# An LSTM and Fourier kernel: operands of input 2 in a home of their own, input 3 rounded behind G's parts, one residual on VectorE

**Profile.** How to read it: one execution, slowest core, us unless ns; L and a number is a source line. 1 busy time by engine, 2 the same in 40 slices (tenths; PEclk the granted TensorE clock), 3 DMA queues, 4 the chain that set the end, 5 groups by cost and what they waited for, 6 DMA issues and landing times. The chain is left out here.

```text
span 217.3 us, 2820 instructions; the slowest of 8 cores (211.3 to 217.3 us)
## 1 busy us (share of the span) xinstructions
PE 205.2 (94%) x950; PEld 168.2 (77%) x950; DVE 152.2 (70%) x337; ACT 93.7 (43%) x155; POOL 36.5 (17%) x57
## 2 busy tenths in 40 slices
PE   7999989999999999999978999999999999999980
PEld 4688857888899899888846887788888888888870
DVE  4756569859975996988791599727980588246964
ACT  5686875835446303542512633165212542136051
POOL 5101000410101140000220015101420023001274
PEclk9999999999999999999999999999999999999998
DMA  5989999960141033331325024240225011210015
GB/s 135 180 251 242 316 317 268 359 227 12 48 64 33 3 92 106 140 100 40 105 54 175 13 84 111 101 142 0 88 104 152 0 50 48 94 54 0 0 49 192
DMA packets 19856, 24.71 MB, mean 114 GB/s; under 512 B 2041, under 2 KB 11001, under 8 KB 19586
## 3 DMA queue, kind: packets, MB, share of 16 engines
q1 hardware_dynamic: 19538, 24.13, 37.2%
q10 hardware_dynamic: 304, 0.41, 0.5%
HBM read 17.98 MB, written 6.55 MB: 113 GB/s over the span
## 5 line engine op out<-in xcount | busy, mean ns | idle before, releaser
L1428 POOL TENSOR_TENSOR x_rstd<-x_ve,minus_half 128x1 f32<-128x1 f32 x16 | 13.8, 862 | 38.0 <-DVE x_ve L1050 38.0
L1428 POOL TENSOR_TENSOR h_rstd<-h_ve,minus_half 128x1 f32<-128x1 f32 x8 | 5.7, 710 | 85.1 <-DVE h_ve L1050 85.1
L514 PE MATMUL psum<-w_hi,left_hi 128*128 128x512 f32 x60 | 16.9, 396 | 0.1
L859 ACT COPY psum<-bias_all 128x512 f32<-128x512 f32 x28 | 16.6, 592 | 0.7
L514 PE MATMUL psum<-w_hi,left_lo 128*128 128x512 f32 x60 | 16.5, 389 | 0.0
L514 PE MATMUL psum<-w_lo,left_hi 128*128 128x512 f32 x60 | 16.2, 390 | 0.0
L847 ACT ACTIVATE gate_c<-psum 128x512 f32<-128x512 f32 x8 | 4.8, 600 | 25.8 <-PE psum L514 25.8
L1093 DVE TENSOR_TENSOR left_lo<-xn,left_hi 128x512 fp32r<-128x512 f32 x5 | 3.4, 689 | 17.5 <-ACT left_hi L822 17.5
L514 PE MATMUL psum<-u_hi,left_hi 128*128 128x512 f32 x56 | 15.3, 389 | 0.0
L514 PE MATMUL psum<-u_hi,left_lo 128*128 128x512 f32 x56 | 15.3, 389 | 0.0
L514 PE MATMUL psum<-u_lo,left_hi 128*128 128x512 f32 x56 | 15.0, 389 | 0.0
(11 more groups left out here) (174 smaller groups left out, 515.5 us busy)
## 6 DMA issues: line engine op xcount, KB each, us to landing
w_lo_raw<-w SPq DMA_DIRECT2D x4, 512.0 KB, 10.9
u_lo_raw<-u SPq DMA_DIRECT2D x4, 512.0 KB, 16.5
stage<-spectrum SPq DMA_DIRECT2D x2, 1024.0 KB, 16.3
blocks_x<-xn SPq DMA_DIRECT2D x7, 256.0 KB, 2.0
x<-blocks_x SPq DMA_DIRECT2D x28, 64.0 KB, 2.0
blocks_x<-gate_f SPq DMA_DIRECT2D x5, 256.0 KB, 2.0
xn<-blocks_x SPq DMA_DIRECT2D x20, 64.0 KB, 2.1
blocks_h<-gate_io SPq DMA_DIRECT2D x5, 256.0 KB, 2.1
```

What stands on the lines that cost most here:

```text
L514: return pe.matmul(bank, left, right, start=False, stop=last, skip_group_check=True)
L859: act.copy(psum[:, bank_of(t, g), :], bias_all[:, g, :]).then_inc(seeded[bank_of(t, g)], 1)
L1428: pool.tensor_tensor(r[:, t, :], ve[:, t, :], minus_half[:], ALU.pow).then_inc(ready, 1)
```

**Timings so far.**

| what | value |
|---|---|
| time, median of 3 runs (lowest to highest) | 217.86 us (217.7 to 218.31) |
| profiled execution: own time, span of its slowest core (core 1) | 219.1 us, 217.3 us |
| spans of cores 0 to 7 | 212.1, 217.3, 214.1, 211.7, 213.6, 211.3, 217.2, 212.9 us |
| granted TensorE clock, by core | 0.991 to 0.997 of full speed |
| busy: TensorE, VectorE, ScalarE, GpSimd | 205.2 (94%), 152.2 (70%), 93.7 (43%), 36.5 us (17%) |
| one VectorE operation on two 128x512 float32 tiles (h_tile, mean of 8) | 691 ns |
| waits of TensorE on core 1: for left_lo of x or h, for left_hi, for the first blank tile | 1.9, 1.5, 1.5 us |
| waits of TensorE on cores 0 and 3 for left_hi or left_lo of h | none listed |
| rounding of x(3) starts, cores 0 to 7 | 61.45, 66.30, 64.75, 61.72, 63.84, 60.98, 65.96, 61.59 us |

**Computes.**

```python
def lstm(input_seq, w, u, bias):             # 8 steps, 1024 rows, 512 columns
    x_proj = jnp.einsum('sbi,ih->sbh', input_seq, w) + bias
    def step(carry, xp_t):
        h_prev, c_prev = carry
        g = xp_t + h_prev @ u                # gates I, F, O (sigmoid) and C (tanh), 512 columns each
        ...
        c = fg * c_prev + ig * c_cand
        h = og * jnp.tanh(c)
        return ((h, c), h)
    ...

def ffn(x, w_freq_real, w_freq_imag, bias):
    y_freq = einsum('bnd,do->bno', fft(x, axis=-1), w_freq_real + 1j * w_freq_imag)
    return real(ifft(y_freq, axis=-1)) + bias

x = L0_attn_input_seq                        # (8, 1024, 512) float32
x = x + layernorm(lstm(layernorm(x), w, u, bias))
x = x + layernorm(ffn(layernorm(x), w_freq_real, w_freq_imag, ffn_bias))
```

**Modification.**

- The left operands of x(2) get tiles of their own (`input2_hi`, `input2_lo`), in room that the folded F takes later; the fold of the last chunk of F waits until x(2)'s last part is done. So x(2) is rounded on ScalarE right behind `tanh_c(0)` and its remainder taken on VectorE ahead of `cell_h(0)`.
- Gate I of step 2 is gathered in Y_BANK, as gate C of step 2 already was in X2_BANK. On TensorE `x_part(2, C)` goes ahead of `h_part(1, C)`, and `x_part(2, I)` ahead of `h_part(1, F)`. `make_g`, which writes these banks, waits for gate I's reading too.
- x(3): its statistics go ahead of `cell_h(1)`, its normalization and block turn ahead of the folding of columns; its rounding on ScalarE goes from ahead of `gate(2, F)` to behind the four `g_hi_part`.
- The residual of step 4 (T - 4) is taken on VectorE between the two last statistics, not on GpSimd.

```diff
--- before.py
+++ after.py
@@ -67,24 +67,24 @@
 
     def bank_of(t, g):
 
-        if (t, g) == (2, C):
-            return X2_BANK
+        if t == 2 and g in (C, I):
+            return {C: X2_BANK, I: Y_BANK}[g]
         return {C: F, I: Y_BANK, O: X2_BANK}[g] if t == 0 else g
 
     def read_before(t, g):
 
         if t < 2:
             return (C, 1) if (t, g) == (1, F) else None
-        if (t, g) == (2, C):
-            return O, 1
-        if (t, g) == (3, C):
-            return C, 2
+        if t == 2 and g in (C, I):
+            return {C: O, I: I}[g], 1
+        if t == 3 and g in (C, I):
+            return g, 2
         return g, t - 1 if g == F else t
 
     def seed_count(t, g):
 
         assert t > 0
-        if g == C and t > 1:
+        if g in (C, I) and t > 1:
             return 1 if t == 2 else t - 1
         return t
 
@@ -188,6 +188,13 @@
         x_after = sb("x_after", [P, T - X_FIRST - 1, D])
 
 
+        with ExitStack() as ahead_of_folding:
+            sb("beside_input2_hi", [P, KC - 1, D], F32, ahead_of_folding)
+            input2_hi = sb("input2_hi", [P, KC, P], F32R, ahead_of_folding)
+            sb("beside_input2_lo", [P, KC - 1, D], F32, ahead_of_folding)
+            input2_lo = sb("input2_lo", [P, KC, P], F32R, ahead_of_folding)
+        input_hi = [left_hi[0], left_hi[1], input2_hi] + [left_hi[1]] * (T - 3)
+        input_lo = [left_lo[0], left_lo[1], input2_lo] + [left_lo[1]] * (T - 3)
         with ExitStack() as folding:
             f_hi = sb("f_hi", [P, KC, D], F32R, folding)
             f_raw, f_lo = raw_and_rounded("f_lo", [P, KC, D], folding)
@@ -310,7 +317,7 @@
         x_lo_ready = sem("x_lo_ready")
         x_done = sem("x_done")
         banks_opened = sem("banks_opened")
-        seeded = {bank: sem(f"seeded{bank}") for bank in (C, I, F, O, X2_BANK)}
+        seeded = {bank: sem(f"seeded{bank}") for bank in (C, I, F, O, X2_BANK, Y_BANK)}
         gate_done = sem("gate_done")
         gate_read = {g: sem(f"gate_read{g}") for g in (C, I, F, O)}
         ic_ready = sem("ic_ready")
@@ -340,6 +347,7 @@
         y_aggregated = sem("y_aggregated")
         y_last_centered = sem("y_last_centered")
         out_ready = sem("out_ready")
+        out_by_vector_ready = sem("out_by_vector_ready")
         out_last_ready = sem("out_last_ready")
 
         block = ctx.enter_context(nc.Block())
@@ -354,6 +362,10 @@
             if t == T - 1:
                 return list(zip((F, O), HALVES))
             return [(LATE_BANKS[max(0, t - (T - LATE))], slice(0, D))]
+
+        def out_count(t):
+
+            return t + 1 if t < T - 4 else t
 
         WARM_PRODUCTS = 7
 
@@ -418,7 +430,10 @@
                 sp.dma_start(stage[r][:], spectrum[r]).then_inc(spectrum_loaded[r], 16)
 
             def store(t):
-                sp.wait_ge(out_ready, t + 1)
+                if t == T - 4:
+                    sp.wait_ge(out_by_vector_ready, 1)
+                else:
+                    sp.wait_ge(out_ready, out_count(t))
                 sp.dma_start(out[t], y_at[t]).then_inc(out_stored[t], 16)
 
             load_x(0)
@@ -572,7 +587,7 @@
             def x_part(t, g):
 
                 bank = psum[:, bank_of(t, g), :]
-                hi, lo = left_hi[1], left_lo[1]
+                hi, lo = input_hi[t], input_lo[t]
                 wait_opened(t, g)
                 for k in range(KC):
                     add_to(bank, hi[:, k, :], w_hi[g][:, k, :])
@@ -711,6 +726,7 @@
             def make_g():
 
                 pe.wait_ge(gate_read[C], 3)
+                pe.wait_ge(gate_read[I], 3)
                 pe.wait_ge(t_hi_ready, 1)
                 pe.wait_ge(t_lo_ready, 1)
                 for j in G_ORDER:
@@ -744,11 +760,11 @@
             first_i_parts()
             first_o_parts()
             first_f_part()
+            x_part(2, C)
             h_part(1, C)
-            x_part(2, C)
             h_part(1, I)
+            x_part(2, I)
             h_part(1, F)
-            x_part(2, I)
             h_part(1, O)
             x_part(2, F)
             turn_h(1)
@@ -817,9 +833,9 @@
 
             def x_hi(t):
                 wait_turned(act, "x", t)
-                if t >= 2:
+                if t > 2:
                     act.wait_ge(x_done, last_x_part(t - 1))
-                act.copy(*operand_views(left_hi[1], "x", t)).then_inc(x_hi_ready, 1)
+                act.copy(*operand_views(input_hi[t], "x", t)).then_inc(x_hi_ready, 1)
 
             def h_hi(t):
                 wait_turned(act, "h", t)
@@ -959,6 +975,7 @@
             weight_hi(("w", O), 1)
             seed(1, F)
             tanh_c(0)
+            x_hi(2)
             weight_hi(("w", F), 0)
             gate(0, O)
             seed(2, C)
@@ -966,8 +983,8 @@
             weight_hi(("u", C), 0)
             h_hi(0)
             weight_hi(("u", C), 1)
-            x_hi(2)
             weights_hi(("u", I))
+            seed(2, I)
             weights_hi(("u", F))
             for t in range(1, T):
                 gate(t, C)
@@ -981,13 +998,13 @@
                 if t == 4:
                     x2_hi_part(2)
                 gate(t, I)
-                seed(t + 1, I)
+                if t > 1:
+                    seed(t + 1, I)
                 if t == 1:
                     weights_hi(("u", O))
                 if t == 2:
                     f_hi_part(2)
                     f_hi_part(3)
-                    x_hi(3)
                 if t == 3:
                     x2_hi_part(0)
                 if t > 4:
@@ -998,6 +1015,7 @@
                 if t == 2:
                     for j in G_ORDER:
                         g_hi_part(j)
+                    x_hi(3)
                 gate(t, O)
                 seed(t + 1, O)
                 if t == 3:
@@ -1036,7 +1054,7 @@
             y_norm(T - 2)
             act.wait_ge(out_last_ready, 1)
             act.dma_start(out[T - 1][:, HALVES[0]], y_at[T - 1][:, HALVES[0]]).then_inc(out_stored[T - 1], 16)
-            act.wait_ge(out_ready, T - 1)
+            act.wait_ge(out_ready, out_count(T - 2))
             act.dma_start(out[T - 2], y_at[T - 2]).then_inc(out_stored[T - 2], 16)
 
         @block.vector
@@ -1086,11 +1104,10 @@
                 normalize(x_st, t, xn[:], x_at[t], x_rstd_ready).then_inc(xn_ready, 1)
 
             def x_lo(t):
-                side = 0 if t == 0 else 1
                 if t == 0:
                     dve.wait_ge(first_half_hi_ready, 1)
                 dve.wait_ge(x_hi_ready, t + 1)
-                dve.tensor_sub(*lo_views(left_lo[side], left_hi[side], "x", t)).then_inc(x_lo_ready, 1)
+                dve.tensor_sub(*lo_views(input_lo[t], input_hi[t], "x", t)).then_inc(x_lo_ready, 1)
 
             def h_lo(t):
                 dve.wait_ge(h_hi_ready, t + 1)
@@ -1211,6 +1228,10 @@
                 dve.wait_ge(y_done, T + n)
                 dve.bn_stats(y_last_bn[:, n, :], psum[:, bank, half]).then_inc(y_summed, 1)
 
+            def take_by_vector(t):
+                dve.wait_ge(y_normed, t + 1)
+                dve.tensor_sub(y_at[t], x_at[t], y_at[t]).then_inc(out_by_vector_ready, 1)
+
             def y_last_norm():
 
                 t, (_, mv, _, r) = T - 1, y_st
@@ -1252,6 +1273,8 @@
                     if r == 0:
                         dve.wait_ge(edge_placed, 1)
                     even, odd = stage[r][:, 2, :], stage[r][:, 1, :]
+                if CHUNK_ORDER[n] == KC - 1:
+                    dve.wait_ge(x_done, last_x_part(2))
                 f = f_raw[:, CHUNK_ORDER[n], :]
                 dve.tensor_copy(f[:, 0:D:HALF], even[:, 0:D:HALF]).then_inc(cols_folded, 1)
                 dve.tensor_add(f[:, 1:HALF], even[:, 1:HALF], even[:, D - 1:HALF:-1]).then_inc(cols_folded, 1)
@@ -1310,11 +1333,11 @@
             cell_ic(0)
             x_norm(2)
             weight_lo(("w", O), 1)
+            x_lo(2)
             cell_h(0)
             weights_lo(("w", F))
             h_lo(0)
             weights_lo(("u", C))
-            x_lo(2)
             weights_lo(("u", I))
             h_stats(0)
             weights_lo(("u", F))
@@ -1347,17 +1370,18 @@
                         g_lo_part(j)
                 if 0 <= t - 4 < EARLY_Y:
                     y_stats(t - 4)
+                if t == 1:
+                    x_stats(3)
                 cell_h(t)
                 if t == 1:
                     fold_rows(0)
                     h_lo(1)
+                    x_norm(3)
+                    turn_blocks("x", 3)
                     fold_columns(0)
                     fold_columns(1)
-                    x_stats(3)
                     f_lo_part(0)
                     f_lo_part(1)
-                    x_norm(3)
-                    turn_blocks("x", 3)
                     fold_rows(1)
                     fold_columns(2)
                     fold_columns(3)
@@ -1416,6 +1440,7 @@
             y_aggregate(T - 2)
             y_add_eps(T - 2)
             y_last_bn_part(0)
+            take_by_vector(T - 4)
             y_offsets(T - 2)
```

(1 more changed line is left out.)

**Effect.** Faster: a run takes 0.62% less time than it did.

The changed kernel took 217.12 us (median of 12 executions) beside 218.14 us for the kernel before (12 executions); the ratio is 0.9938, with a 95% interval of 0.9913 to 0.9964. Timed a second time, in five rounds, it took 217.24 beside 218.39 us, ratio 0.9937 (0.9897 to 0.9977). The medians are of all executions; ratios, means and counts of executions leave out the executions in the chip's slower state (here 2 of the 12 of the changed kernel). So it is faster by about 0.6%, some 1.35 us, where 3.2 us were forecast.

What follows compares the result with a forecast made beforehand. TensorE (94% busy) was taken to bound the kernel, timed by its slowest core; gains of 1.3, 1.3 and 0.6 us sum to 3.2 us, from 217.86 to about 214.6 us. Predicted 214.5 us, 8 times in 10 between 213.0 and 216.2.

Steps and rivals of the forecast that it cites:

- second term: At h(3) on core 1: late x(3) makes TensorE lose 2.45 us; about half of that goes, -1.3 us.
- First term: Start of step 1 on core 1: x(2)'s part in front covers nearly all of TensorE's loss at h(0), -1.3 us.
- Third term: Tail: VectorE's 1.53 us wait for a root behind GpSimd's residual goes, less 0.69 us VectorE pays, -0.6 us.

**Why the prediction had the sign right and the size wrong.**

The forecast was 214.5 us, with a gain of 3.2 us in three terms: 1.3 us at the start of step 1, 1.3 us of the wait for h(3), 0.6 us in the tail. Measured were 217.12 and 217.24 us, a gain of about 1.35 us by the ratio of 0.994. The direction held, the time lay outside the range.

**Main cause: the wait for h(3) stayed on the slowest core.** The step that failed is the second term: that TensorE's wait of 2.45 us for h(3) came from input 3's late arrival, and that half of it would go. Input 3's delay did go: gate F of step 2 started 6.1 us earlier on the slowest core (60.72 instead of 66.82 us). But TensorE waited 2.26 us and, in a second trace, 2.36 us for h(3), as long as before (2.45 and 2.10 us). Two things were missed:

- The rounding of input 3 was moved behind G's four high parts. VectorE stands 3.3 us on it, on every core. So the product of gate O of step 2, which gives h(2), starts at 70.9 to 72.0 us everywhere, where four cores had started it at 69.8 to 70.5, and from there on there is no time in hand. The forecast saw this delay, but held that it could cost the early cores about 1 us of wait at most and that they had 5 us in hand. Measured, cores 3 and 5, two of those four, waited 1.87 and 2.26 us, and core 5 was the slowest of all (215.4 us, against 211.3 us in the trace of the kernel before).
- The path from there to h(3) goes twice through DRAM, with h(2) and with x2(0) (and h(3) itself goes a third time). The forecast has no term for these trips. The two took 12.7 to 12.8 us together on four of eight cores, 13.6 on one and 15.0 to 15.5 on three; with nothing in hand nearly the whole excess is waited for, which held on all 16 cores of two traces within 0.6 us (0 to 2.36 us of wait at 12.7 to 15.5 us of trips). In the kernel with the residual of step 4 put back on GpSimd it held on seven cores of eight; the eighth waited 1.0 us more than its excess, with 10.1 us for h(3)'s own trip. Before the change, core 1's trips were 14.1 us, beside 15.4 on core 5 after it: the 3.1 us that VectorE is earlier at the product of gate O were down to 1.9 us at the remainder of h(3), and TensorE itself had become 1.7 us earlier.

With that one move undone (input 3 rounded ahead of gate F again, all else as changed) the longest wait in two traces was 0.33 and 0.83 us, and the kernel took 215.94 us beside 217.24 us on the same chip, ratio to the kernel before 0.9896 (0.9863 to 0.9930) instead of 0.9937 (0.9897 to 0.9977). On another chip, without the changed kernel beside it, its ratio was 0.9924 (0.9866 to 0.9982). So the traces show that the move keeps the wait; what it costs in time, some 0.8 us in the mean, has an uncertainty of as much. It is less than the product of gate O gained (2.2 us), since VectorE then waits 1.0 to 1.9 us for M's first products on TensorE; the early place hides h(2)'s trip, not x2(0)'s.

The wait has a last part that no run touched. On the slowest core h(3) was rounded at 110.08 us, but VectorE took its remainder only at 112.36 us, behind its work on x2(2) and x(5), and TensorE stood 1.13 us more for it. Whether taking the remainder first would pay was not tried.

**On top of the wait comes the clock.** On the changed kernel's slowest core the granted clock was 1.00 up to 112 us, in the first half of the wait, and 0.69 in the next 4 us, and three groups of matmuls took 4.46 instead of 2.72 us: 1.74 us more, a stretch at the lower level of 1.2 GHz. The second trace has such a stretch too (0.82 and 0.75, behind 2.36 us of wait). Core 6 of the first waited longer than core 5 (2.35 us), kept 2.4 GHz and ended 1.9 us earlier. The forecast had no such term; nor did its trace of before, where 2.45 us of wait passed at 1.00. But it is not shown to be part of the shortfall: on the chip of the second timing the slowest core's mean clock was under 0.9875 (here 0.985) in 11 of 20 executions of the kernel before and in 3 of 9 of the changed one. The Trainium skill, "TensorE: Matmul & The Clock Gate", section "What's actually happening", says that the clock is gated by how busy the engine has been recently; the drop behind the wait agrees, the core that waited longer and kept its clock shows that the length of the wait alone does not tell it.

**First term, 1.3 us at the start of step 1: mis-sized, and lost again.** The forecast said that x(2)'s part, put in front, covers TensorE's wait for h(0) and a slow stretch behind it. The wait did go, but the price was taken from the slowest core of one execution, and that execution took 219.1 us where the median was 217.86. A second trace of the kernel before has a slowest core without a wait for h(0). Between the slowest cores of the first two traces the product of gate O of step 1 came 1.7 us earlier (48.99 and 47.31 us), between those of the second two 0.5 us (48.00 and 47.48). Over the 16 cores of two traces each, it starts at 47.73 us before and at 47.09 us after, 0.64 us earlier, not 1.3. With this part alone (input 2's own tiles, the lent banks and TensorE's new order) the kernel was not faster at all (ratio 1.0046, 0.9991 to 1.01): all eight cores then waited for h(3), 0.2 to 3.4 us, the two longest with 10.6 us for h(3)'s own trip. A lead of TensorE is worth nothing where its next wait is for another engine's chain.

**Third term, the tail: right in mechanism, too small.** The residual of step 4, taken on VectorE, lets GpSimd make the reciprocal root earlier. Forecast 0.6 us, measured 0.9 us in the mean of the cores, and it was lost again when only the residual of step 4 was put back on GpSimd (5.5 to 5.6 became 6.3 to 6.5 us from the last matmul to the end of the span). The forecast subtracted VectorE's own 0.69 us from GpSimd's 1.29 us. But that operation (0.67 us, from 208.95 us) ran while GpSimd was still making the root (until 209.33 us), all but 0.3 us of it. Now the last matmul sets the start of the last statistics: they come 0.03 us behind it instead of 0.91.

**A term nobody had counted.** The device time beyond the slowest core's span rose from 1.79 to 2.13 us, and every variant of the changed kernel has it too (2.04 to 2.14 us, also the one with input 2's part alone). It takes 0.3 us off the gain. What in the change makes it was not tried.

**The sum as measured.** On the chip where both were timed in five rounds, the slowest core's span went from 216.39 to 214.47 us in the mean: 0.9 us of that is the tail, some 1.0 us lie ahead of the last matmul, where 2.6 were forecast. The mean of all cores went from 213.48 to 212.44 us, so ahead of the last matmul it gained some 0.1 us only. Take away the 0.35 us outside the spans, and 1.6 us are left, beside 1.4 by the ratio.

**Why the trips are long on some cores** is open. Loading inputs 5 to 7 later did not do away with them (one core still had 7.94 and 7.56 us; ratio 1.0042). The last DMA of x2(0) on the slowest core landed 3.47 us after its issue. The Trainium skill, "DMA: Bandwidth & Descriptors", section "Latency and other measured facts", gives an HBM latency of 0.2 us on average and 2 us under high load; the spread of 1.1 to 1.5 us between cores for the same trip is of that size, but no run here shows which traffic causes it.

**What to carry to other kernels.**

A kernel timed by its slowest core has to be read on all cores and, where the slow one changes from run to run, in more than one trace: look for the wait that the slow cores have in common, here the one for h(3), and ask how much time each core has in hand there when its DRAM round trips are at their longest, not at their median. When an engine that never waited for a tile is made to stand behind a new one, the fast cores lose their reserve, and the next slow transfer takes the gain. An operation that moves to an engine that stands idle ahead of the same result costs nothing while it runs in the idle time; only what runs past its new end is to be subtracted.

**What the runs showed of the hardware.**

The same 256 KB written and read back in blocks through DRAM took 6.0 to 7.6 us on the eight cores of one execution, from block turn to rounding (h(3) took 6.7 to 7.6 us there from its product to the rounding, and 10.6 us on two cores of the kernel with input 2's part alone), and which cores were slow changed from trace to trace. In and behind a wait of 2.26 us for h(3) TensorE ran partly at half clock (mean granted clock 0.69 and 0.89 in two windows of 4 us); on another core of the same execution, with 2.35 us, it did not. With input 2's part alone a core fell so behind one wait of 1.92 us (0.70 and 0.87); with the loads of inputs 5 to 7 put later a core kept 1.00 through 2.39 us. Where the early rounding kept the waits under 1 us, none of the slowest cores in 12 executions had a mean clock under 0.9875, against 3 of 9 of the changed kernel and 11 of 20 of the kernel before on that chip; on the other chip it was 1 of 8.
